# Five stages of a transformer kernel merged into one stage with a chain of steps for each batch

## What was changed

The programs of the five stages become one stage, `chain`. Every step is a function of the attention's number `a` and the batch `b`, with semaphores for each batch; a table `HOME` gives each step its bank of PSUM, and each engine's order of steps is written out. Statistics, the fp8 rounding and product and the last layer are done for one batch (128 columns) at a time. Copies are dealt out anew: ScalarE takes the strips' and the sums' copies whole, where VectorE had half of them or one batch. No filler products are left but 12 and 7 around batch 0's fp8 transposes and product. `fp8_product` and `last_layer` go, and `build` calls `chain` in place of the five.

```diff
-        third = attention(c, 2, "Q")
-        product = fp8_product(c)
-        own = attention(c, 3, "Q", own_keys=True, causal=True, finish="relu_add")
-        fourth = attention(c, 4, "P", finish="relu_twice")
-        last = last_layer(c, out)
+        rest = chain(c, out)
...
-def fp8_product(c):
...
+HOME = {
+    "raw": ((1, 7), (7, 2), (1, 7),),
...
+}
...
+def chain(c, out):
...
+        both = lambda n: [sem(f"{n}{b}") for b in range(B)]
+        halves = lambda n: [both(f"{n}_{k}_") for k in range(2)]
+        at = lambda step, a, b: HOME[step][a - 2][b]
+        bank = lambda step, a, b: c.bank[at(step, a, b)]
...
+    @run.gpsimd
...
+        root(1, 0)
+        root(1, 1)
+        st.passed(pool)
+        key_strips()
+        clean(3, 0)
+        root(2, 0)
+        root(2, 1)
+        clean(3, 1)
+        root(3, 0)
+        gate_rows()
+        root(3, 1)
+        normal_x(1)
+        normal_x(0)
+        clean(4, 1)
+        clean(4, 0)
+        root(4, 0)
+        root(4, 1)
+        shift(1)
+        shift(0)
+        root(5, 0)
+        keep(0)
+        root(5, 1)
+        root(6, 0)
+        keep(1)
+        root(7, 0)
+        root(6, 1)
+        root(7, 1)
...
+    @run.tensor
...
+        def sums(a, b, n):
+            pe.wait_ge(exp_done[n][b], 2 * (a - 1))
+            if a == 3:
+                pe.wait_ge(v_done[b], 1)
+            for g in range(4):
+                for j in (2 * n, 2 * n + 1):
+                    last = pe.matmul(bank("sums", a, b)[32 * j:32 * j + DK + 1, toks(g)], c.V[a - 1][:, b, 4 * g + j, :],
+                                     PrT[b][j][:, g, :], start=True, stop=True)
+            last.then_inc(o_full[b], 1)
+
+        def turn(a, b):
+            pe.wait_ge(o_taken[b], a - 1)
+            for g in range(4):
+                last = pe.transpose(bank("turn", a, b)[:, toks(g)], OS[b][:, toks(g)], c.ident)
+            last.then_inc(t_full[b], 1)
+
+        def rounded(b):
+            pe.wait_ge(q8_done[b], 1)
+            pe.transpose(bank("rounded", 2, b).bitcast(BF16)[:, 0:128], xq[:, b, :], c.identb[:, :]).then_inc(q8_turned[b], 1)
+
+        def product(b):
+            pe.wait_ge(q8_taken[b], 1)
+            pe.matmul(bank("product", 2, b)[:, 0:D], qT[:, b, :], c.kq[:, :], start=True, stop=True).then_inc(y8_full[b], 1)
+
...
+        raw(2, 0)
+        raw(2, 1)
+        queries(2, 0)
+        queries(2, 1)
+        strips(2, 0)
+        scores(2, 0, 1)
+        strips(2, 1)
+        scores(2, 0, 0)
+        scores(2, 1, 1)
+        pe.wait_ge(max_done[1][0], 1)
+        scores(2, 1, 0)
+        maxima(2, 0)
+        weights(2, 0, 0)
+        pe.wait_ge(max_done[1][1], 1)
+        weights(2, 0, 1)
+        maxima(2, 1)
+        sums(2, 0, 0)
+        weights(2, 1, 0)
+        pe.wait_ge(exp_done[1][0], 2)
+        weights(2, 1, 1)
+        sums(2, 0, 1)
+        sums(2, 1, 0)
+        sums(2, 1, 1)
+        turn(2, 0)
+        turn(2, 1)
+        turn_back(2, 0)
+        result(2, 0)
+        turn_back(2, 1)
+        result(2, 1)
+        keep_warm(c, pe, 12, idle)
+        st.passed(pe)
+        rounded(0)
+        product(0)
+        keep_warm(c, pe, 7, idle)
+        pe.wait_ge(y8_taken[0], 1)
+        rounded(1)
+        product(1)
+        raw(3, 0)
+        keys(0)
+        queries(3, 0)
+        pe.wait_ge(y8_taken[1], 1)
+        values(0)
+        raw(3, 1)
+        key_strips(0)
+        strips(3, 0)
+        queries(3, 1)
+        values(1)
+        pe.wait_ge(ks_done[0], 1)
+        keys(1)
+        scores(3, 0, 1)
+        strips(3, 1)
+        pe.wait_ge(v_done[0], 1)
+        key_strips(1)
+        scores(3, 0, 0)
+        scores(3, 1, 1)
+        maxima(3, 0)
+        scores(3, 1, 0)
+        pe.wait_ge(max_done[1][1], 2)
+        weights(3, 0, 0)
+        weights(3, 0, 1)
+        maxima(3, 1)
+        sums(3, 0, 0)
+        sums(3, 0, 1)
+        weights(3, 1, 0)
+        weights(3, 1, 1)
+        turn(3, 0)
+        sums(3, 1, 0)
+        turn_back(3, 0)
+        sums(3, 1, 1)
+        result(3, 0)
+        turn(3, 1)
+        raw(4, 0)
+        queries(4, 0)
+        turn_back(3, 1)
+        result(3, 1)
+        raw(4, 1)
+        strips(4, 0)
+        queries(4, 1)
+        scores(4, 0, 1)
+        scores(4, 0, 0)
+        strips(4, 1)
+        pe.wait_ge(max_done[1][0], 3)
+        scores(4, 1, 0)
+        maxima(4, 0)
+        scores(4, 1, 1)
+        pe.wait_ge(max_done[0][1], 3)
+        weights(4, 0, 0)
+        weights(4, 0, 1)
+        maxima(4, 1)
+        sums(4, 0, 0)
+        weights(4, 1, 0)
+        sums(4, 0, 1)
+        weights(4, 1, 1)
+        turn(4, 0)
+        sums(4, 1, 0)
+        turn_back(4, 0)
+        sums(4, 1, 1)
+        result(4, 0)
+        turn(4, 1)
+        turn_back(4, 1)
+        normal(0)
+        result(4, 1)
+        first(0)
+        first_back(0)
+        normal(1)
+        first(1)
+        first_back(1)
+        normal_last(0)
+        hidden(0, 0)
+        hidden(0, 1)
+        pe.wait_ge(h_done[0][0], 1)
+        normal_last(1)
+        hidden(1, 1)
+        pe.wait_ge(h_done[1][0], 1)
+        hidden(1, 0)
+        second(0)
+        second(1)
...
+    @run.vector
...
+        def maxima(a, b, n):
+            dve.wait_ge(s_full[n][b], a - 1)
+            low, high = at(f"scores{n}", a, b)
+            where = T[b][:, :, 2 * n:2 * n + 2, 3, 0].rearrange("p g j -> p j g")
+            if high == low + 1:
+                last = v.tensor_reduce(where, c.P[:, low:high + 1, :].rearrange("p j (g k) -> p j g k", g=4), AX.X, ALU.max, negate=True)
+            else:
+                for k, i in enumerate((low, high)):
+                    last = v.tensor_reduce(where[:, k, :], c.bank[i].rearrange("p (g k) -> p g k", g=4), AX.X, ALU.max, negate=True)
+            last.then_inc(max_done[n][b], 1)
+
+        def product_moments(b):
+            dve.wait_ge(out_taken[b], 1)
+            moments(2, b, c.X, 1e-5)
+
+        def product_normal(b):
+            normal(b, 2, c.xb).then_inc(xb_done[b], 1)
+
+        def rounding(b):
+            dve.wait_ge(xb_done[b], 1)
+            fp8_round(c, dve, xq[:, b, :], c.xb[:, b, :], c.rscales[:, 0:1], [work[:, b, i, :] for i in range(5)], step[b]).then_inc(q8_done[b], 1)
+
+        def product(b):
+            dve.wait_ge(y8_taken[b], 1)
+            v.tensor_tensor(yb[:, b, :], y8[:, b, :], c["bias2"], ALU.add).then_inc(y8_added[b], 1)
+            dve.wait_ge(y8_added[b], 1)
+            v.scalar_tensor_tensor(c.X[:, b, :], yb[:, b, :], c.gates[:, 6:7], c.X[:, b, :], ALU.mult, ALU.add).then_inc(y8_added[b], 1)
+
...
+        entry(2, 0)
+        entry(2, 1)
+        lows(2, 0)
+        lows(2, 1)
+        maxima(2, 0, 1)
+        maxima(2, 0, 0)
+        maxima(2, 1, 1)
+        maxima(2, 1, 0)
+        strip_maxima(2, 1)
+        normalise(2, 0)
+        normalise(2, 1)
+        finish(2, 0)
+        product_moments(0)
+        finish(2, 1)
+        product_moments(1)
+        st.passed(dve)
+        product_normal(0)
+        rounding(0)
+        product_normal(1)
+        rounding(1)
+        product(0)
+        entry(3, 0)
+        product(1)
+        key_lows(0)
+        lows(3, 0)
+        entry(3, 1)
+        lows(3, 1)
+        key_lows(1)
+        maxima(3, 0, 1)
+        maxima(3, 0, 0)
+        maxima(3, 1, 1)
+        maxima(3, 1, 0)
+        normalise(3, 0)
+        finish(3, 0)
+        entry(4, 0)
+        normalise(3, 1)
+        whole_queries(0)
+        finish(3, 1)
+        lows(4, 0)
+        entry(4, 1)
+        whole_queries(1)
+        lows(4, 1)
+        maxima(4, 0, 1)
+        maxima(4, 0, 0)
+        maxima(4, 1, 0)
+        maxima(4, 1, 1)
+        strip_maxima(4, 1)
+        normalise(4, 0)
+        finish(4, 0)
+        last_moments(0)
+        normalise(4, 1)
+        last_normal(0)
+        gain(0)
+        finish(4, 1)
+        last_moments(1)
+        first(0)
+        first_moments(0)
+        last_normal(1)
+        gain(1)
+        gate_first(0)
+        add_first(0)
+        second_moments(0)
+        first(1)
+        first_moments(1)
+        second_normal(0)
+        gate_first(1)
+        add_first(1)
+        second_moments(1)
+        second_normal(1)
+        hidden(0)
+        hidden(1)
+        store(0)
+        store(1)
```

More of the change, by code:

```diff
@@ L81, in sb, with beside, passed @@
         return tile
+    def beside(self, region):
+        at = [self.c.regions[region][0]]
+        def sb(what, shape, dt=F32):
+            tile = self.c.nc.alloc_sbuf_tensor_at(f"{self.name}_{what}", shape, dt, offset=at[0])
+            at[0] += -(-width(shape[1:]) * BYTES.get(dt, 4) // 32) * 32
+            assert at[0] <= self.c.regions[region][1], (self.name, what)
+            return tile
+        return sb
+    def passed(self, eng):
+        eng.wait_ge(self.c.cleared, self.index)
     def enter(self, eng):
@@ L284, in _ @@
                 routed.on_sync(sp)
[L285 to L289, removed]
+                rest.on_sync(sp)
```

(293 more changed lines are left out.)

199 lines of the change are left out of this document (added).

## What the kernel has to compute

```python
x = x + tanh(g_xattn[2]) * L2_xattn(layernorm(x), ctx, ctx)      # 16 heads of 8, keys from ctx
y = (x_norm_bf16 / s_in).astype(float8_e4m3fn) @ k_q * (s_in * s_k)   # L2_ffn
x = x + tanh(g_ffn[2]) * (y.astype(bf16) + bias)
# L3_xattn on layernorm(x):
a = relu(mha_causal(inp, inp, inp) @ Wo1 + bo1); a = layernorm(inp + a) * g1 + b1
c = relu(mha(ctx, ctx, a) @ Wo2 + bo2);          c = layernorm(c + c) * g2 + b2
x = x + tanh(g_xattn[3]) * (layernorm(c + relu(c @ Wf + bf)) * g3 + b3)
# L3_ffn on layernorm(x):
h = float_quantize(relu(x_norm @ w1.T + b1), 4, 3)
x = x + tanh(g_ffn[3]) * float_quantize(h @ w2q.T + b2q, 5, 10)
```

## Where the time went without the edit

| | |
|---|---|
| three timed runs | 223.88, 241.7, 241.7 us |
| the profiled execution | 224.16 us |
| its span on the slowest core (core 4) | 221.4 us; all cores 219.5 to 221.4 us |
| mean granted TensorE clock of the cores | 0.996 to 0.999 |
| busy TensorE, VectorE, ScalarE, GpSimd | 204.3, 126.4, 86.3, 55.0 us |
| filler products, whole span | 54.1 us of TensorE's busy time |

### One profiled run, no edit

How to read it: one execution, slowest core, us unless ns; L and a number is a source line. 1 busy time by engine, 2 the same in 40 slices (tenths; PEclk the granted TensorE clock), 3 DMA queues, 4 the chain that set the end, 5 groups by cost and what they waited for, 6 DMA issues and landing times.

```text
span 221.4 us, 4445 instructions; the slowest of 8 cores (219.5 to 221.4 us)
## 1 busy us (share of the span) xinstructions
PE 204.3 (92%) x1703; PEld 150.7 (68%) x1721; DVE 126.4 (57%) x400; ACT 86.3 (39%) x233; POOL 55.0 (25%) x85
## 2 busy tenths in 40 slices
PE   0799979899999999999999999999999999999992
PEld 0677668699999667649978866764476655675451
DVE  1269993578855666457486245547565166627433
ACT  2029995472324324413442312440344523261110
POOL 1200439587894100021020010002330002001510
PEclk9999999999999999999999999999999999999999
DMA  6999999500000069850000000000000000000000
GB/s 190 273 282 303 346 324 342 183 0 3 1 1 3 0 207 349 252 192 0 0 4 1 3 0 0 3 0 3 0 0 0 3 3 0 0 3 0 1 0 24
DMA packets 3908, 18.27 MB, mean 83 GB/s; under 512 B 816, under 2 KB 1200, under 8 KB 3248
## 3 DMA queue, kind: packets, MB, share of 16 engines
q1 hardware_dynamic: 3744, 16.88, 24.4%
q0 software_dynamic: 144, 1.11, 1.6%
HBM read 17.86 MB, written 0.13 MB: 81 GB/s over the span
## 4 chain that ended last, share of the span: by engine, by line
PE 74%; DVE 12%; POOL 5%; issue 4%; DMA 2%; ACT 1%; POOLq 0%; DVEq 0%; ACTq 0%
PE P L385 13%; PE P L1307 6%; PE P L1054 5%; PE P L1299 4%; PE P L1278 4%; PE P L1259 4%; PE P L1039 3%; PE P L1041 3%; PE P L1040 3%; PE P L675 3%; POOL experts_ew_low L357 2%; PE P L697 2%; PE P L685 2%; PE P L1784 2%; PE P L1806 2%
## 5 line engine op out<-in xcount | busy, mean ns | idle before, releaser
L385 PE MATMUL P<-zeros 128*128 128x512 bf16 x205 | 54.1, 380 | 0.8 <-ACT attn_Qs L1433 0.2
L385 PEld LDWEIGHTS P<-zeros 128*128 128x128 bf16 x221 | 20.6, 100 | 15.3
L1500 DVE TENSOR_REDUCE attn_q_strips<-P 128x8 fp32r<-128x1024 f32 x16 | 19.6, 1225 | 6.1 <-PE P L1278 5.9
L1440 ACT ACTIVATE attn_PrT<-P 128x512 f32<-128x512 f32 x32 | 17.1, 597 | 10.4 <-PE P L1299 10.3
L486 POOL TENSOR_TENSOR rstd<-attn_ve,minus_half 128x1 f32<-128x1 f32 x8 | 4.6, 577 | 59.1 <-DVE attn_ve L478 59.1
L1095 ACT ACTIVATE experts_gelu<-P 128x256 f32<-128x256 f32 (+1 forms) x24 | 9.0, 383 | 14.8 <-PE P L1041 10.8
L357 POOL TENSOR_TENSOR experts_ew_low<-ew,experts_ew_high 128x704 fp32r<-128x704 f32 x8 | 14.1, 1760 | 0.6
L1039 PE MATMUL P<-experts_x_high,experts_ew_high 128*128 128x256 f32 (+1 forms) x48 | 14.1, 293 | 0.0
L486 POOL TENSOR_TENSOR rstd<-attn_in_ve,minus_half 128x1 f32<-128x1 f32 x8 | 4.4, 551 | 38.7 <-DVE attn_in_ve L478 38.5
L1307 PE MATMUL P<-attn_PrT,V 128*9 128x128 f32 x256 | 13.6, 273 | 0.0
L1041 PE MATMUL P<-experts_x_low,experts_ew_high 128*128 128x256 f32 (+1 forms) x48 | 13.5, 282 | 0.0
(11 more groups left out here) (296 smaller groups left out, 421.8 us busy)
## 6 DMA issues: line engine op xcount, KB each, us to landing
ew<-in_ew SPq DMA_DIRECT2D x8, 544.0 KB, 23.6
ew<-in_ew SPq DMA_DIRECT2D x1, 4096.0 KB, 16.4
pack_router<-in_router SPq DMA_DIRECT2D x1, 1360.0 KB, 27.1
router_pack_expert_bias<-in_expert_bias SPq DMA_DIRECT2D x1, 1280.0 KB, 19.8
pack_ones<-in_ones POOLq DMA_DIRECT2D x1, 1088.0 KB, 13.2
pack_attention<-in_attention SPq DMA_DIRECT2D x1, 1024.0 KB, 19.0
pack_rows<-in_rows SPq DMA_DIRECT2D x1, 861.0 KB, 11.2
pack_last<-in_last SPq DMA_DIRECT2D x1, 576.0 KB, 27.8
```

The lines of the kernel that those rows point to most:

```text
L385: pe.matmul(bank, c.warm[:, 0:128], c.warm[:, :], start=True, stop=True)
L1440: s.activation(PrT[b][j][:, :, :].rearrange("p g q -> p (g q)"), pair[j // 2][:, j % 2, :], ACT.Exp).then_inc(exp_done, 1)
L1500: v.tensor_reduce(T[b][:, :, 2 * n:2 * n + 2, 3, 0].rearrange("p g j -> p j g"), pair[n].rearrange("p j (g k) -> p j g k", g=4), AX.X, ALU ...
```

## Measured

The edit cost 1.4% of the run time.

The changed kernel takes 226.5 to 226.9 us against 223.5 to 223.9 us before: 1.0136 of the time before, 95% interval 1.0083 to 1.019, so 1.4% slower. These are two runs of each kernel; two more of each (233.62 and 234.68 us after, 241.7 us twice before), in which some cores stood at a lower clock than in the others, are left out of the comparison. The profiled execution is the one of 234.68 us: its cores 0 and 4 (232.9 and 232.3 us) had a TensorE clock of 0.56 in the causal attention, where the other six had 0.98 to 1.00. What follows is read on core 2, whose span is 221.7 us and which had 1.00 there.

The account below looks back on a forecast made before the run. Time was taken as set by each batch's chain of small steps and the points where one batch waits for the other. Gains of 2, 3.5, 3 and 1 us gave 224.2 - 9.5 = 214.7 us, range 206 to 222 us.

Parts of the forecast that it names:

- the clock would stay at 1.00 without the fillers: The five merged stages: TensorE's granted clock, 1.00 before, was left unchanged in the forecast of 214.7 us.
- the way to the other side: Fourth attention: without fillers the clock halves, its 12.5 us of needed products take twice that, 227 us; slower overall 0.11.
- Their place in the sum: Fillers that stood just ahead of a ready step: taking them out was to gain 1 us.
- the three terms of the schedule: Gains of 2 us at the fp8 product, 3.5 us leaving the causal attention, 3 us at the passage to the last layer.
- the fp8 product done batch by batch: fp8 product: rounded batch by batch, batch 0 can go on about 2 us sooner.
- batch 0's leaving early: Causal attention to the next attention's strips: about half of the 6.8 us passage covered by batch 1's products, 3.5 us.
- predicted for the last layer: Passage to the last layer: the same early leaving, with operands of 128 columns instead of 256, gains 3 us.
- the rounding of both batches together grows: fp8 stage on VectorE: more, smaller instructions lengthen the rounding and hit batch 1; no size given, terms kept low for it.

## Afterwards

### Why the prediction was wrong

**The main cause of the measured outcome is TensorE's clock.** The change took out the filler products of three attentions and of the last layer, and in the third and fourth attention and the last layer the granted clock then fell from 1.00 (2.4 GHz) to 0.50 (1.2 GHz) for about 38 of the last 91.5 us on a core whose clock held in the causal attention. Sixteen products of the sums over the values took 1.81 to 1.88 us in the two attentions instead of 0.98 us. With 85 fillers put back and nothing else changed, the clock of the profiled execution was 0.998 to 1.000 on all cores, those products took 0.98 us again, and the kernel took 218.46 us, 0.9776 of the time before, instead of 1.0136. With 53 put back, two cores kept 1.00 and had spans of 212.4 and 213.0 us, and cores with a mean of 0.95 had 220.1 to 220.5 us.

The Trainium skill, "TensorE: Matmul & The Clock Gate", in Part 1 on the HAM clock gate, says of this clock that "the default state is throttled, and activity releases the throttle." The traces of the changed kernel agree: after a spell with TensorE busy for 2.24 of 4 us the clock falls (0.81 in the next 2 us, 0.50 from 140 to 144 us), and after 3.99 busy of 4 us it comes back (1.00 at 146 to 148 us).

**The step that failed: that the clock would stay at 1.00 without the fillers.** The prediction put the sum on VectorE's and the batches' chains at the clock of the trace before, and named a fall of the clock only as the way to the other side, limited to the fourth attention, at 227 us. That condition came true, in the fourth attention and in the third and the last layer as well. That the time, 226.5 to 226.9 us, is near that figure is luck: the figure doubles all needed products of one attention, while the half clock was spread over three stages and hit the part of their products that lay on the chain. The rows showed what was at stake: 9.1 of TensorE's 21.6 us in the fourth attention and 8.7 of the last layer's 17.1 us were fillers. Their place in the sum was 1 us to be gained; what they gave was the clock, about 10 us: the old kernel with 127 of them taken out took 234.2 us, 1.043 of its time.

**The gain of the schedule itself: right in sign, and near the sum in size only where few fillers are in the way.** The prediction's sum was 9.5 us less. With 53 fillers, the two cores at full clock had 212.4 and 213.0 us beside spans of 219.5 to 221.4 us before: 6.5 to 9.0 us less. With the 85 fillers that held the clock on every core, the launch gained 5.6 us, and there the three terms of the schedule came out smaller than predicted. Batch 0 enters the causal attention at 157.22 us instead of 158.50 (1.3 us for the fp8 product done batch by batch, where 2 were predicted; batch 1 does so at 158.67, no sooner). The fourth attention's first strips start at 181.79 instead of 184.67 us (2.9 us up to there, 1.6 of them since the entry, where 3.5 were predicted for batch 0's leaving early). From there to the end of the slowest core's span it takes 34.9 instead of 36.7 us (1.8 us, where 3 were predicted for the last layer).

Batch 0's transposes of the causal attention did come 3.6 us sooner, at 174.28 instead of 177.84 us; but from them to its strips it is now 7.5 us, where it was 6.8. On TensorE the strips stand behind batch 1's way back, five fillers and the transpose of batch 1's new input (181.68 us), and on VectorE the last part of their copy stands behind batch 1's residual and ends at 181.47 us. So part of the lead is handed back, and by the order more than by the fillers: without any there, in the changed kernel, the passage takes 7.3 us (173.94 to 181.19 us).

**VectorE's finer work cost batch 0 as well as batch 1.** The prediction said that the rounding of both batches together grows and that this hits batch 1. VectorE's busy time in the fp8 stretch rose from 4.16 to 5.68 us, and with the 85 fillers the rounding takes 1.9 us for each batch (152.18 to 154.06 and 154.35 to 156.23 us) where it took 2.8 us for both together (153.09 to 155.85 us). Batch 0's scaled product was copied by 155.47 us, but the addition of its bias on VectorE stands behind batch 1's rounding and starts at 156.15 us. That is 0.7 us of the 2 that batch 0 was to gain.

### What to carry to other kernels

Products that fill a wait look like cost in a list of groups, yet the granted clock of the stretch is what they pay for: before taking them out, ask in each stage how much of TensorE's busy time is needed work, above all at the entry of a stage, and price the half clock on the products that follow, as they were slowed here until the clock came back. The busy share alone does not settle it, as the last section shows. To judge a new schedule, compare it at equal clock; here the same change took 2.2% off the time with 85 fillers and added 1.4% without them. Fillers also cost: at a clock of 1.00, 85 of them gave spans of 215.0 to 216.7 us, 53 gave 212.4 and 213.0 us. So they are best dosed to the idle time, and then the clock is looked at on every core, as that of one core does not vouch for another.

### What was not expected of the hardware

A TensorE that the profile shows nearly busy can still lose its clock. In the merged kernel with 53 fillers, cores 1 and 2 ran the same program, and on both TensorE was busy for 5.45 of the 6 us from 130 to 136 us; in the next 2 us core 1 had a clock of 0.76, while core 2 stayed at 1.00. Cores of one launch also part ways: in the changed kernel's profiled execution cores 0 and 4 had 0.56 in the causal attention and spans of 232.9 and 232.3 us, core 2 had 1.00 there and 221.7 us. What in the mix of products, or else on the core, makes the difference was not tried, and the cause stays open.
